# Middle-batch, middle-expert and norm loops of a decoder layer written out on all engines

## The diff under test

Ten loops at run time become loops of the program that writes the instructions: batches 1 and 2 of self-attention on SyncE's queue, GpSimd, ScalarE, TensorE and VectorE; the middle experts on GpSimd, ScalarE, TensorE and VectorE; and GpSimd's four norms of the cross-attention. The engines' work and its order stay; each round has its own instructions, and the values in its waits and addresses are constants. The same is done in both versions of the program.

```diff
 # SyncE's queue, GpSimd and VectorE, self-attention: the same edit in each
             def program(plan):
                 body(Place(0, True, False), plan)
-                with sp.Fori(0, B - 2) as i:
+                for i in range(0, B - 2):
                     body(Place(i + 1, False, False), plan)
                 body(Place(B - 1, False, True), plan)
...
 # TensorE (and ScalarE) of self-attention
-                with pe.Fori(0, B - 2) as i:
+                for i in range(0, B - 2):
                     for t in range(H):
                         step(Place(i + 1, False, False), plan, t)
...
 # mixture: GpSimd, ScalarE, TensorE, VectorE
-        with pool.Fori(2, E // 2) as i:
+        for i in range(2, E // 2):
             copy_w1(2 * i, 0)
             copy_w1(2 * i + 1, 1)
...
-        with act.Fori(1, E // 2) as i:
+        for i in range(1, E // 2):
             gelu(2 * i, 0)
             gelu(2 * i + 1, 1)
...
-        with pe.Fori(0, E // 2 - 2) as i:
+        for i in range(0, E // 2 - 2):
             hidden(2 * i + 2, 0)
             outputs(2 * i + 1, 1, 2 * i + 2)
...
-        with dve.Fori(1, E - 2) as e:
+        for e in range(1, E - 2):
             for hf in range(2):
                 add(e, hf, e + 1)
...
 # GpSimd, norms of the cross-attention
-                with pool.Fori(0, B) as b:
+                for b in range(0, B):
                     layer_norm(b)
```

More of the change, by code:

```diff
@@ L566, in program @@
                 body(Place(0, True, False), plan)
-                with pool.Fori(0, B - 2) as i:
+                for i in range(0, B - 2):
                     body(Place(i + 1, False, False), plan)
@@ L660, in program @@
                     step(Place(0, True, False), plan, t)
-                with act.Fori(0, B - 2) as i:
+                for i in range(0, B - 2):
                     for t in range(H):
@@ L1084, in program @@
                 body(Place(0, True, False), plan)
-                with dve.Fori(0, B - 2) as i:
+                for i in range(0, B - 2):
                     body(Place(i + 1, False, False), plan)
```

## What the kernel has to compute

```python
x = _layernorm(x + _L0_attn_ref(x, Q, K, V, O))            # softmax over 256 keys, causal
x = _layernorm(x + _L0_xattn_ref(x, ctx, ctx, Wq, bq, Wk, bk, Wv, bv, Wo, bo, mask))   # 512 keys
x = _layernorm(x + _L0_ffn_ref(x, norm_weight, gate_w, w1, b1, w2, b2))

# _L0_ffn_ref, cut:
t = x * rsqrt(mean(x * x) + 1e-6) * norm_weight
gate_scores, expert_idx = top_k(tokens @ gate_w.T, 2)      # combine: softmax of the two scores
for W1, B1, W2, B2, c in experts:                          # all 8 experts on all 1024 tokens
    acc = acc + c[:, None] * (gelu(tokens @ W1.T + B1) @ W2.T + B2)
```

## Baseline

| | |
|---|---|
| time, median of 3 runs | 299.99 us (299.47 to 300.2) |
| the profiled execution's own time | 300.3 us |
| its span in the profile | 298.8 us |
| TensorE busy | 270.5 us (91%) |
| VectorE busy | 174.2 us (58%) |
| ScalarE busy | 162.8 us (54%) |
| GpSimd busy | 90.0 us (30%) |
| instructions in the profile | 7004 |
| moved by the two instruction queues | 0.28 and 0.16 MB |

### Its profile

The page is one execution under the profiler, slowest core; times in us unless marked ns, Lnnn a source line. Parts: engine busy times, 40 slices in busy tenths (PEclk is TensorE's granted clock), DMA queues, the critical chain, the costliest instruction groups (busy, mean ns, idle before and its releaser), DMA issues.

```text
span 298.8 us, 7004 instructions
## 1 busy us (share of the span) xinstructions
PE 270.5 (91%) x2210; PEld 199.8 (67%) x2210; DVE 174.2 (58%) x741; ACT 162.8 (54%) x459; POOL 90.0 (30%) x199
## 2 busy tenths in 40 slices
PE   7888999989999999999999898898998999999960
PEld 3657677786876968778677875664563577777760
DVE  2676745477684667845578585565564743333383
ACT  2377856767767686785882044444676434433300
POOL 1053523435443363435561021014344100100021
PEclk9999999999999999999999999999999999999995
DMA  7920100001003010121001304810000000000002
GB/s 215 329 41 10 43 12 10 1 23 35 3 29 88 22 31 0 52 55 35 21 1 43 70 0 110 254 33 5 1 3 0 0 2 1 0 0 3 1 5 75
DMA packets 23372, 12.42 MB, mean 42 GB/s; under 512 B 7362, under 2 KB 23077, under 8 KB 23333
## 3 DMA queue, kind: packets, MB, share of 16 engines
q1 hardware_dynamic: 21810, 11.25, 14.1%
q10 hardware_dynamic: 1526, 0.74, 0.9%
HBM read 10.18 MB, written 1.70 MB: 40 GB/s over the span
## 4 chain that ended last, share of the span: by engine, by line
PE 69%; DVE 13%; issue 6%; DMA 4%; POOL 3%; ACT 2%; SPq 1%; DVEq 0%; POOLq 0%; ACTq 0%
PE pd L1276 8%; PE ps L711 8%; PE ps L718 5%; PE pd L826 4%; PE ps L238 4%; PE px L838 4%; PE ps L1241 4%; PE px L1241 3%; PE pd L824 3%; PE px L857 3%; DVE nmaxx L300 2%; PE px L861 2%; PE px L859 2%; DVE early L931 2%; PE pd L838 2%
## 5 line engine op out<-in xcount | busy, mean ns | idle before, releaser
L552 POOL TENSOR_TENSOR prob<-prob,rinv 128x128 f32<-128x128 f32 x64 | 25.7, 402 | 89.8 <-DVE rinv L949 89.6
L554 POOL TENSOR_TENSOR prob<-prob,rinv 128x256 f32<-128x256 f32 x64 | 39.3, 615 | 0.0
L942 DVE CUSTOM_DVE_ANT_0 prob<-pd,causal 128x128 f32<-128x128 f32 x64 | 18.3, 286 | 35.1 <-PE pd L826 15.0
L711 PE MATMUL ps<-early,big 128*128 (+1 forms) x128 | 31.9, 388 | 1.8 <-ACT big L601 1.2
L1620 ACT ACTIVATE early<-pd 128x1024 f32<-128x1024 f32 x16 | 16.4, 1023 | 29.2 <-PE pd L1705 29.2
L610 ACT ACTIVATE prob<-prob,nmax 128x256 f32<-128x256 f32 x64 | 31.9, 499 | 0.0
L617 ACT ACTIVATE prob_T<-px 128x384 f32<-128x384 f32 x32 | 15.6, 489 | 26.6 <-PE px L838 26.5
L1386 DVE SCALAR_TENSOR_TENSOR k_op<-pd,comb,k_op 128x128 f32<-128x128 f32 x48 | 13.5, 344 | 26.1 <-PE pd L1276 26.1
L1276 PEld LDWEIGHTS pd<-k_op 128*128 128x128 f32 x224 | 26.3, 192 | 3.4 <-issue 2.9
L711 PEld LDWEIGHTS ps<-early,big 128*128 128x128 f32 x128 | 22.5, 190 | 7.2 <-ACT big L601 1.6
L944 DVE CUSTOM_DVE_ANT_0 prob<-pd,causal 128x256 f32<-128x256 f32 x64 | 26.8, 420 | 0.1
(11 more groups left out here) (236 smaller groups left out, 597.6 us busy)
## 6 DMA issues: line engine op xcount, KB each, us to landing
q_op<-q_parts_d SPq DMA_DIRECT2D x12, 192.0 KB
big<-in_L_ffn_w SPq DMA_DIRECT2D x4, 512.0 KB, 5.9
k_op<-k_parts_d SPq DMA_DIRECT2D x36, 32.0 KB
q_parts_d<-q_parts SPq DMA_DIRECT2D x4, 192.0 KB, 1.9
z_T<-in_L_attn_K ACTq DMA_DIRECT2D x2, 256.0 KB, 5.2
z_T<-in_L_attn_Q SPq DMA_DIRECT2D x2, 256.0 KB, 5.7
big<-in_L_attn_V SPq DMA_DIRECT2D x1, 512.0 KB, 8.2
rope<-const_rope SPq DMA_DIRECT2D x1, 512.0 KB, 6.2
```

Of the source, the lines that this page charges most:

```text
L552: nc.gpsimd.tensor_tensor(prob[:, s, 0:P], prob[:, s, 0:P], rinv[:, s, 0:1].broadcast_to((P, P)), ALU.mult)
L554: nc.gpsimd.tensor_tensor(prob[:, s, P:3 * P], prob[:, s, P:3 * P], rinv[:, s, 1:2].broadcast_to((P, S)), ALU.mult).then_inc(prob_ready, 1)
L711: last = nc.tensor.matmul(bank[:, i * S:(i + 1) * S], qk_T[:, 8 * i + j, :], x_T[:, bass.ds(b * S, S)], start=True, stop=True)
```

## Expected

TensorE was taken to set the pace, idling mostly for VectorE. Terms of 0.5, 0.2, 0.3 us and half of 0.3 us made about 1.1 us, less 0.1 us: 299.99 to 299.0 us, range 297.7 to 300.4 us.

## Timing with the edit

New time over old: 0.9907, so faster.

The kernel with the loops written out takes 297.3 us (median of 4 runs, 297.16 to 297.53) where the kernel before took 299.85 us in the same series: a ratio of 0.9907, 95% interval 0.9881 to 0.9933.

A forecast was written before the change was run, and what follows sets the result against it.

The forecast's parts named there:

- TensorE's waits there: Two middle self-attention batches: TensorE waits 3.3 us, mostly for VectorE; about 1.1 us of it was to go.
- the last batch: Yardstick in self-attention, already written out with constants: the same waits are 0.4, 0.5 and 0.2 us, without a context copy.
- naming ScalarE beside it: Nearly all of the 1.1 us was to come from branches and register arithmetic leaving VectorE's and ScalarE's streams.
- the keys: TensorE's wait for rotated keys in the middle batches, 1.3 us, forecast to fall by 0.5 us.
- the projection: TensorE's wait for a projection's bank in the middle batches, 1.2 us, forecast to fall by 0.2 us.
- the back edge: TensorE's single 0.5 us wait for masked scores at the attention loop's back edge, forecast to fall by 0.3 us.
- the context copy: TensorE's 0.3 us wait for the context copy in the middle batches; half was estimated to go.
- The middle experts: Loop over the middle experts: no gain, since TensorE is busy for 14.00 of 14.00 us in two rounds.
- GpSimd's norms: GpSimd's norms of the cross-attention, whose written-out loops were counted as gaining nothing.
- The danger named: Longer straight code must be brought in, so TensorE stalls, notably in the expert loop: near 301.5 us; slower given 0.14.

## Afterwards

### Why the prediction was right in the attention and wrong in the sum

The kernel went from 299.85 to 297.3 us, 2.55 us where 1.0 us was forecast. There are two main causes of similar size: the time that VectorE's loop in the attention cost TensorE, which was forecast, and a wait of VectorE at the very end of the program, which was not.

- **VectorE's loop over the two middle batches of self-attention: about 1.0 us.** The prediction took TensorE's waits there, 3.3 us in all, set them against the last batch, which was written out already, and got 1.1 us, then 1.0 us. Measured between the first scores of the first batch and the scores of heads 4 to 7 of the last batch, the time fell from 118.50 to 117.46 us. With VectorE's loop alone written out it was 117.61 us, so VectorE's stream was the cause, as argued; naming ScalarE beside it was not borne out, since the other four engines' loops together account for the remaining 0.15 us at most. Term by term: 0.5 us for the keys (1.3 to 0.8 us) and 0.2 us for the projection (1.2 to 1.0 us) came as forecast, 0.5 us came at the back edge where 0.3 us was forecast, and of the context copy's 0.3 us nothing went where half was taken.

The back edge shows how this is read. The chain before, around 86 us; DVEq is VectorE's sequencer, "issue" waits for nothing that the profile shows, and L1085 is the loop:

```profile
86.07 0.04 DVEq L1085
86.11 0.03 issue
86.14 0.08 DVEq L1085
86.22 0.21 DVE xb_T L927
...
86.63 0.05 DVEq L59
86.68 0.13 issue
86.81 0.27 DVE prob L942
...
87.51 0.55 PE pd L838 x3
```

TensorE's turn of the probabilities at 87.51 us hangs on VectorE, which is late with masking the scores because it first finishes its batch and goes through the loop's instructions. After, the same place has no VectorE in it:

```profile
86.11 0.11 PE ps L749
86.22 0.08 issue
86.31 0.52 PE pd L838 x3
86.82 0.86 PE ps L711 x4
```

- **The end of the program: about 1.2 to 1.5 us, which the prediction left out.** Here the step failed: the sum stopped at TensorE's waits and took the end for fixed. In the kernel before VectorE passed the last barrier, at which all engines meet, at 298.8 us, the other engines at 297.0 us, with an instruction load of about 8 KB as the only transfer; in the kernel after all passed at 295.2 us. It is not the loops: with all of them kept and four instructions added to a version of VectorE's program that is never run, VectorE passed with the others and the kernel took 298.79 us against 300.04 us (ratio 0.9958, 0.9934 to 0.9982). With all loops written out and 40 such instructions added, VectorE was 1.5 us late again and the kernel took 299.28 us (ratio to the kernel before 0.9979, 0.9955 to 1.0003; without the 40 it was 0.9907 and 0.9936). So where VectorE's last instruction stands in its stream decides, and that writing out the loops moved it off the bad place was luck. With 212 such instructions in place of four, all loops kept, the wait went too, but the medians differ by only 0.22 us (299.99 against 300.21 us, ratio 0.9975, 0.9948 to 1.0001), and single runs of one kernel spread over 2 us; so the size of this cause rests on the traces and on the kernel with four.

By the spans 1.8 us went; 0.6 us of it came back as more time between the span's end and the end of the measured time (1.5 us before, 2.1 us after), which leaves 1.2 us. With the four instructions added 0.3 to 0.4 us came back (1.8 to 1.9 us), which leaves 1.4 to 1.5 us by the traces and 1.25 us by the medians. With the attention's 1.04 us and 0.14 us behind it, 1.2 us makes 2.4 of the 2.55 us.

What is bad about the place no run shows by itself. That VectorE waits there for an instruction load is the author's estimate, and so are the blocks of 128 and 256 instructions of the expectations. The estimate rests on two counts. In the trace of the kernel after, four of queue 14's loads of 8192 bytes start at 21.9, 61.6, 96.3 and 130.9 us, when VectorE has started 65, 193, 323 and 449 instructions: 126 to 130 apart, from 65 on. The loads between these start at other counts, 76 and 234 among them, and may be other engines'. And the two kernels that are late have 1601 and 1857 instructions in VectorE's assembled stream, labels left out, which is 256 apart and in both 65 behind a multiple of 128; those with 1605, 1813, 1817, 1861 and 1897 are not late. In the kernel before, the last load in the span ends at 297.39 us and VectorE's last instruction comes 1.4 us later; with the 40 instructions added one ends at 295.72 us and the last instruction comes 1.3 us later. A load at this place is not enough for a wait: in the kernel after one goes on from 295.11 to 295.51 us, and VectorE passes at 295.2 us without it.

Just ahead of the last instruction stands a jump. VectorE's branch over the other version and its next instruction, before:

```profile
L111 DVEq COMPARE_BRANCH  x1: 63/63/63, 293.0 to 293.0; - x1
```

```profile
L1456 DVEq DRAIN  x1: 66/66/66, 296.2 to 296.2; - x1
```

VectorE's last work ends at 293.77 us (293.17 and 0.60), so 2.4 us pass behind the jump; they run beside the last store and cost nothing, since the other engines pass the barrier only at 297.0 us, unlike the 1.8 us that follow. Not every load comes with a wait: in the kernel after TensorE was busy for 14.00 of 14.00 us in two rounds of the experts, with a load on queue 8 at 256.4 us. At the end, with its second instruction behind a jump, VectorE came 1.8 us late. Whether the jump is needed for this no run shows: none took it away.

- **The middle experts gave nothing, as forecast.** TensorE was busy for 14.00 of 14.00 us before and after. With only the attention's loops written out, and VectorE's last instruction off the bad place, the kernel was as fast as with all of them, within the interval (ratio to the kernel before 0.991, 0.9877 to 0.9942, against 0.9907 and 0.9936). GpSimd's norms, counted as nothing, and everything else between the last batch's scores and the last normalisation gave 0.14 us.
- **The danger named, that longer straight code makes TensorE stall, did not come.** Queue 8 made 20 loads in place of 17, and TensorE's waits fell. The nearest thing to it was VectorE's wait at the end, and that was in the kernel before.
- **What stays open.** SyncE passed the barrier 3.9 us behind the start of the last normalisation in the kernel before and 3.5 us behind it in the kernel after; among the other kernels it is 3.5 to 3.9 us, and this was not traced further. Which engine a load belongs to is not in the traces, and no other place than the two late ones was found to be bad, so steps of 128 and of 256 instructions are not told apart there. What the extra 0.3 to 0.6 us behind the span are was not found.

### What to carry to other kernels

Before summing what a change takes off the chain of waits, look at the stretch between the last work and the span's end: which engine passes the final barrier last, and whether any work or only an instruction load stands ahead of it. Here a change of code length alone won 1.25 us there (four instructions that are never run) and lost most of a gain (40 of them: ratio to the kernel before 0.9979, where it was 0.9907 and 0.9936 without), so compare two versions between fixed points inside the kernel before crediting the edit. Where TensorE waited for VectorE in a loop and at its edge, writing out VectorE's loop alone brought 0.89 of 1.04 us here; a loop in which TensorE was fully busy gave nothing.

### What the runs showed of the hardware that was not expected

Four instructions that are never executed changed the time by 1.25 us (300.04 to 298.79 us, ratio 0.9958, 0.9934 to 0.9982), since they moved VectorE's last instruction in its stream and a wait of 1.8 us went; 40 of them in the other kernel brought a 1.5 us wait back, 44 and 80 did not. The span of the profile is not the measured time: the difference was 1.5 us in the kernel before, where VectorE is late, and 1.8 to 1.9 us once it is not; with all loops written out it was 2.1 us, and 1.8 us when VectorE is late again. So the span's 3.5 us between the kernels before and after stood for 2.9 us of the same two executions.
